# Attention over 16 heads of width 8: from four batches of spread queries to tiles of two batches with block diagonal keys

### What does this kernel compute?

```python
# x: (64, 64, 128); B=64 batches, S=64 tokens, D=128
x = x + xattn(ctx_1024, layernorm(x), ...)   # first attention: 8 heads of 64
h = layernorm(x)                             # input of the second part
hn = _layernorm(h, ln1_g, ln1_b)
q = (hn @ wq + bq).reshape(b, s, 16, 8).transpose(0, 2, 1, 3)
k = (hn @ wk + bk).reshape(b, s, 16, 8).transpose(0, 2, 1, 3)
v = (hn @ wv + bv).reshape(b, s, 16, 8).transpose(0, 2, 1, 3)
scores = einsum('bhqd,bhkd->bhqk', q, k) / sqrt(8)
o = einsum('bhqk,bhkd->bhqd', softmax(scores), v).transpose(0, 2, 1, 3).reshape(b, s, 128)
h = h + (o @ wo + bo)
hn2 = _layernorm(h, ln2_g, ln2_b)
idx = argmax(hn2 @ gate_w + gate_b)          # one of 8 experts per token
out = x + h + (relu(hn2 @ w1[idx] + b1[idx]) @ w2[idx] + b2[idx])
```

### What does the change do?

A slot of the second stage becomes a tile of two batches (128 tokens), and the stage has 32 slots. Queries are used as projected: the stationary operand of a score matmul is 32 partitions (four heads) by 64 queries of one batch, and the moving operand is 32 partitions by 256 columns, four heads by 64 keys, block diagonal. POOL makes those keys, one multiplication with a mask of heads per group, and the 16 DMAs per group are gone. The eight score matmuls of a tile lie on four row quarters and two column halves of the array, in two parts of four. The scores of a tile fill two banks (`bank01`, 1024 columns) and its transposes two others (`bank23`), and neither pair alternates. Values take 16 matmuls with 64 stationary columns and 18 moving ones. The copies of Q and K go from DVE to ACT.

```diff
+        bank01 = ctx.enter_context(nc.psum_tensor("bank01", [P, 1024], F32))
+        bank23 = ctx.enter_context(nc.psum_tensor("bank23", [P, 1024], F32))
...
-            def spread_heads(g, par):
-                sp.wait_ge(qk_done, g + 1)
-                apart(sp)
-                wait(sp, f_s_psum, GB * (g - 1))
-                src = qT[par].rearrange("p (b q) -> p b q", b=GB)
-                dst = qh[par].rearrange("p (b h q) -> p b h q", b=GB, h=FH)
-                for h in range(FH):
-                    pp = slice(FD * h, FD * h + FD)
-                    sp.dma_start(dst[pp, :, h, :], src[pp]).then_inc(qh_in[par], 16)
...
+            def key_blocks(g, par):
+                pool.wait_ge(qk_done, g + 1)
+                wait(pool, f_s_psum, 2 * (g - 1))
+                apart(pool)
+                pool.tensor_tensor(kbd[par].rearrange("p (b j k) -> p b j k", b=GB, j=QUADS),
+                                   kT[par].rearrange("p (b j k) -> p b j k", b=GB, j=1)
+                                   .to_broadcast([P, GB, QUADS, S]),
+                                   cst[:, C_HH:C_HH + 4].rearrange("p (b j k) -> p b j k", b=1, k=1)
+                                   .to_broadcast([P, GB, QUADS, S]), ALU.mult).then_inc(kbd_ready, 1)
...
             def slot2(i, j):          # ScalarE
+                s, g, par = FU * i + j, 2 * i + j // 2, j // 2
+                if j % 2 == 0 and valid(g + 1, GROUPS):
+                    qk_copy(g + 1, 1 - par)
+                    v_copy(g + 1, 1 - par)
+                if j % 2 == 1 and valid(g + 2, GROUPS):
+                    hnT_copy(g + 2, par)
+                if valid(s, TILES):
                     f_exps(s, j % 2)
+                if valid(s - 1, TILES):
+                    oT_copy(s - 1, (j - 1) % 2)
+                if valid(s - 2, TILES):
+                    gT_copy(s - 2, j % 2)
+                if valid(s, TILES):
+                    f_pT(s, j % 2)
...
             def slot2(i, j):          # VectorE
+                s, g, par = FU * i + j, 2 * i + j // 2, j // 2
+                if valid(s, TILES):
                     f_row_max(s, j % 2)
+                if valid(s - 1, TILES):
+                    f_norm(s - 1, (j - 1) % 2)
+                if valid(s - 2, TILES):
+                    b_apply(s - 2, j % 2)
+                if j % 2 == 0 and valid(g + 2, GROUPS):
+                    a_apply(g + 2, par)
+                if j % 2 == 1 and valid(g + 3, GROUPS):
+                    a_stats(g + 3, 1 - par)
+                if valid(s - 1, TILES):
+                    a_need[0] = 2 * i + (j - 1) // 2 + 1
+                    xf_add(s - 1)
+                    b_stats(s - 1, (j - 1) % 2)
+                if valid(s - 2, TILES):
+                    lg_copy(s - 2)
...
-            def f_scores_quad(s, par, b, q, a):
-
-                for k in range(2):
-                    n = b * FH + 4 * a + 2 * k
-                    last = pe.matmul(bS[q][:, (2 * a + k) * S:(2 * a + k + 1) * S], qh[par][:, n * S:(n + 2) * S],
-                                     kT[par][:, b * S:(b + 1) * S], start=True, stop=True)
-                if a == QUADS - 1:
-                    last.then_inc(f_s_psum, 1)
+            def f_scores_half(s, g, par, tt, part):
+
+                if part == 0:
+                    pe.wait_ge(qk_done, g + 1)
+                    pe.wait_ge(kbd_ready, g + 1)
+                    wait(pe, f_sub, s)
+                else:
+                    pe.wait_ge(f_s_half, s + 1)
+                for r in (2 * part, 2 * part + 1):
+                    rp = slice(32 * r, 32 * r + 32)
+                    for b in range(2):
+                        n = 2 * tt + b
+                        last = pe.matmul(bS[r % 2][64 * b:64 * b + 64, part * QUADS * S:(part + 1) * QUADS * S],
+                                         qT[par][rp, n * S:(n + 1) * S],
+                                         kbd[par][rp, n * QUADS * S:(n + 1) * QUADS * S], start=True, stop=True)
+                last.then_inc(f_s_psum if part else f_s_half, 1)
...
+            def f_transposes(s, q):
                 pe.wait_ge(f_exp, s + 1)
                 wait(pe, f_pT_done, s)
+                for c in range(8):
+                    last = pe.transpose(bk[2 + c // 4][:, (c % 4) * P:(c % 4 + 1) * P],
+                                        df[q][:, c * P:(c + 1) * P], ident)
+                last.then_inc(f_pT_psum, 1)
+
+            def f_values(s, g, par, tt, q):
                 pe.wait_ge(f_pT_done, s + 1)
                 pe.wait_ge(v_done, g + 1)
                 wait(pe, f_on, s)
                 wait(pe, f_oT_done, s)
+                wait(pe, gT_done, s - 1)
+                for c in range(8):
+                    for b in range(2):
+                        m, n = PAIR_AT[c], 2 * tt + b
+                        last = pe.matmul(bk[6][64 * b:64 * b + 64, m * VW:(m + 1) * VW],
+                                         pT[q][:, c * P + 64 * b:c * P + 64 * b + 64],
+                                         vb[par][:, (8 * n + m) * VW:(8 * n + m + 1) * VW], start=True, stop=True)
                 last.then_inc(f_o_psum, 1)
...
             def slot2(i, j):          # TensorE
+                s, g, par = FU * i + j, 2 * i + j // 2, j // 2
+                if valid(s - 1, TILES):
+                    old = j % 2 == 0
+                    f_values(s - 1, g - 1 if old else g, (par + old) % 2, (j - 1) % 2, (j - 1) % 2)
+                if j % 2 == 0 and valid(g + 1, GROUPS):
+                    qk(g + 1, 1 - par)
+                    v(g + 1, 1 - par)
+                if j % 2 == 1 and valid(g + 2, GROUPS):
                     h_transposes(g + 2, par)
+                if valid(s + 1, TILES):
+                    nxt = (g + 1, 1 - par) if j % 2 else (g, par)
+                    f_scores_half(s + 1, nxt[0], nxt[1], (j + 1) % 2, 0)
+                if valid(s - 1, TILES):
+                    on_transpose(s - 1, (j - 1) % 2)
+                if valid(s + 1, TILES):
+                    f_scores_half(s + 1, nxt[0], nxt[1], (j + 1) % 2, 1)
+                if valid(s - 2, TILES):
+                    g_transpose(s - 2, j % 2)
+                if valid(s, TILES):
+                    f_transposes(s, j % 2)
+                if valid(s - 1, TILES):
+                    wo(s - 1, (j - 1) % 2)
+                if valid(s - 2, TILES):
+                    gate(s - 2, j % 2)
```

More of the change, by code:

```diff
@@ L41 @@
 NOWHERE = float(1 << 20)
-VW = 34
+VW = 18
+FU = 4
+FITER = TILES // FU
+PAIR_AT = (0, 1, 4, 5, 2, 3, 6, 7)
 C_ID, C_COS, C_SIN, C_TRI, C_HH = 0, 128, 192, 256, 384
@@ L50 @@
 R_N = 8 + E
-K_G1, K_B1, K_BQ, K_BK, K_BV0, K_BV1, K_G2, K_B2, K_MB1 = range(9)
+K_G1, K_B1, K_BQ, K_BK, K_BV, K_G2, K_B2, K_MB1 = range(8)
 K_N = K_MB1 + E * FC
@@ L114, in build @@
         kvT = [sb(f"kvT{i}", [P, GB * P]) for i in range(2)]
-        qbd = [[sb(f"qbd{i}_{p}", [P, GB * P]) for p in range(PAIRS)] for i in range(2)]
+        qbd_all = sb("qbd_all", [P, 2 * PAIRS * GB * P])
+        qbd = [[qbd_all[:, (PAIRS * i + p) * GB * P:(PAIRS * i + p + 1) * GB * P] for p in range(PAIRS)]
+               for i in range(2)]
         kk_all = sb("kk_all", [P, 2 * PAIRS * GB * P])
@@ L126, in build @@
         prT = [sb(f"prT{i}", [P, 512]) for i in range(2)]
-        nmax = [sb(f"nmax{i}", [P, 8]) for i in range(2)]
-        esum = [sb(f"esum{i}", [P, 8]) for i in range(2)]
-        rsum = [sb(f"rsum{i}", [P, 8]) for i in range(2)]
+        nmax = [sb(f"nmax{i}", [P, FH]) for i in range(2)]
+        esum = [sb(f"esum{i}", [P, PAIRS]) for i in range(2)]
+        rsum = [sb(f"rsum{i}", [P, FH]) for i in range(2)]
         uT = [sb(f"uT{i}", [P, XH * P]) for i in range(2)]
@@ L134, in build @@
         qT = [pw[:, i * GB * S:(i + 1) * GB * S] for i in range(2)]
-        qh = [sb("qh0", [P, GB * FH * S]), kk_all]
         kT = [pw[:, (2 + i) * GB * S:(3 + i) * GB * S] for i in range(2)]
-        vb = [sb(f"vb{i}", [P, GB * QUADS * VW]) for i in range(2)]
-        df = kvn
-        on = [sb(f"on{i}", [P, S]) for i in range(2)]
+        kbd = [sb(f"kbd{i}", [P, GB * QUADS * S]) for i in range(2)]
+        vb = [sb(f"vb{i}", [P, GB * 8 * VW]) for i in range(2)]
+        df = [qbd_all[:, i * FH * S:(i + 1) * FH * S] for i in range(2)]
+        pT = uT
+        on = [sb(f"on{i}", [P, P]) for i in range(2)]
         oT = [sb(f"oT{i}", [P, P]) for i in range(2)]
@@ L177, in build @@
         sorted_rows = nc.dram_tensor("sorted_rows", [BLOCKS * P, ROW], F32).ap()
-        bk = [psum(f"bank{i}") for i in range(8)]
+        bank01 = ctx.enter_context(nc.psum_tensor("bank01", [P, 1024], F32))
+        bank23 = ctx.enter_context(nc.psum_tensor("bank23", [P, 1024], F32))
+        bk = [bank01[:, 0:512], bank01[:, 512:1024], bank23[:, 0:512], bank23[:, 512:1024]]
+        bk += [psum(f"bank{i}") for i in range(4, 8)]
         consts_in = sem("consts_in")
@@ L269, in build @@
         v_done = sem("v_done")
-        qh_zero = sem("qh_zero")
```

(125 more changed lines are left out.)

99 lines of the change are left out of this document (19 added, 80 removed).

### Where does the old version spend its time?

One profiled execution on the slowest core, in us unless ns is written; L12 is line 12 of the kernel. 1 busy time (PEld: TensorE's weight loads), 2 busy tenths in 40 slices (PEclk: granted clock), 3 DMA queues, 4 the chain that ended last, 5 costly groups with the idle time before them and its releaser, 6 DMA issues.

```text
span 987.9 us, 18461 instructions
## 1 busy us (share of the span) xinstructions
PE 817.4 (83%) x5023; PEld 728.5 (74%) x5024; DVE 462.9 (47%) x1474; ACT 409.0 (41%) x1274; POOL 352.0 (36%) x516
## 2 busy tenths in 40 slices
PE   3899989999999995599999999999999964078884
PEld 2677777787778773589898989889888852067774
DVE  1544555555555543245555555554554333035453
ACT  1565565556565652133333343432443220034442
POOL 5554454444454435012222222222221124723332
PEclk9999999999999998575767676775776557589998
DMA  3349000000000000000000000000000001222220
GB/s 136 119 166 230 17 11 11 12 20 11 11 11 0 1 1 1 9 6 7 7 6 7 6 6 5 5 5 5 5 5 7 1 1 56 105 83 73 67 67 17
DMA packets 27897, 32.54 MB, mean 33 GB/s; under 512 B 13252, under 2 KB 23367, under 8 KB 27216
## 3 DMA queue, kind: packets, MB, share of 16 engines
q1 hardware_dynamic: 25072, 25.73, 9.6%
q0 software_dynamic: 2784, 6.32, 1.9%
HBM read 18.49 MB, written 11.90 MB: 31 GB/s over the span
## 4 chain that ended last, share of the span: by engine, by line
PE 64%; issue 12%; DVE 8%; ACT 4%; DVEq 4%; POOL 3%; SPq 1%; DMA 1%; POOLq 0%; ACTq 0%
PE bank L1176 16%; PE bank L1197 9%; PE bank L1119 6%; PE bank L1186 5%; PE bank L1096 4%; PE bank L1111 4%; DVEq L338 3%; ACT oT L675 3%; PE bank L1104 3%; PE bank L1084 2%; PE bank L1085 2%; PE bank L1087 2%; PE bank L1088 2%; POOL pr L479 2%; PE bank L1157 1%
## 5 line engine op out<-in xcount | busy, mean ns | idle before, releaser
L592 ACT ACTIVATE pr<-bank,nmax 128x128 f32<-128x128 f32 x256 | 90.7, 366 | 89.6 <-DVE nmax L767 89.6
L667 ACT ACTIVATE prT<-bank 128x512 f32<-128x512 f32 x64 | 38.2, 597 | 200.3 <-PE bank L1186 200.3
L1197 PE MATMUL bank<-vb,prT 128*128 128x34 f32 x512 | 93.9, 340 | 28.0 <-ACT oT L675 27.3
L1197 PEld LDWEIGHTS bank<-vb,prT 128*128 128x128 f32 x512 | 88.2, 259 | 37.6 <-ACT prT L667 37.1
L1176 PE MATMUL bank<-pw,qh 128*128 128x64 f32 x512 | 100.5, 345 | 9.5 <-DMA qh<-pw 9.5
L1176 PEld LDWEIGHTS bank<-pw,qh 128*128 128x128 f32 x512 | 99.1, 276 | 10.0 <-DMA qh<-pw 9.9
L479 POOL TENSOR_TENSOR pr<-pr,rsum 128x512 f32<-128x512 f32 x64 | 66.6, 1041 | 110.7 <-DVE rsum L788 110.7
L1176 PE MATMUL bank<-pw,kk_all 128*128 128x64 f32 x512 | 102.0, 345 | 0.0
L1176 PEld LDWEIGHTS bank<-pw,kk_all 128*128 128x128 f32 x512 | 100.5, 278 | 0.0
L859 DVE TENSOR_REDUCE nmax<-bank 128x8 f32<-128x512 f32 x64 | 44.2, 691 | 107.6 <-PE bank L1176 107.6
L1186 PE MATMUL bank<-cst,pr 128*128 128x128 f32 x256 | 92.5, 366 | 0.0
(11 more groups left out here) (163 smaller groups left out, 1737.9 us busy)
## 6 DMA issues: line engine op xcount, KB each, us to landing
sorted_rows<-fillb SPq DMA_DIRECT2D x39, 128.5 KB, 8.9
kvraw<-kv_rows SPq DMA_DIRECT2D x16, 256.0 KB, 2.7
qbd<-sorted_rows SPq DMA_DIRECT2D x27, 128.5 KB
x<-x_tiles SPq DMA_DIRECT2D x1, 2048.0 KB, 8.2
w1s<-moe_w SPq DMA_DIRECT2D x1, 2048.0 KB, 8.5
w2s<-moe_w SPq DMA_DIRECT2D x1, 2048.0 KB, 13.7
qh<-pw SPq DMA_DIRECT2D x128, 8.0 KB
kk_all<-pw SPq DMA_DIRECT2D x128, 8.0 KB
```

Source lines behind the costliest of these rows:

```text
L592: last = act.activation(pr[q][:, p * P:(p + 1) * P], bS[q][:, p * P:(p + 1) * P], ACT.Exp, bias=nmax[q][:, p:p + 1], accum_out=esum[q][:, ...
L1197: last = pe.matmul(bk[3][:, a * VW:(a + 1) * VW], prT[q][:, a * P:(a + 1) * P], vb[par][:, n * VW:(n + 1) * VW], start=True, stop=True)
```

### How fast was the old version?

| what | value |
|---|---|
| median of 3 runs | 990.77 us (987.82 to 997.27) |
| profiled execution, its own time and span | 990.17 us, 987.9 us |
| first score matmul of the second stage | 405.0 us from the span's start |
| first instruction of the routing behind it (DVE, L961) | 811.8 us |
| 500 to 550 us: PE, PEld, DVE, ACT, POOL busy | 46.92, 44.93, 26.09, 18.77, 13.89 us |
| granted TensorE clock, 50 to 400 us | 0.97 |
| granted TensorE clock, 500 to 550 and 700 to 750 us | 0.67 and 0.70 |

### What was predicted before the run?

Second attention, paced by TensorE's instructions, then by a serial cycle per tile: 8.5 us per tile, 272 for 32, plus 14 of tail, from near 394 to near 680 us instead of 812. About 132 us saved: 860 us, range 825 to 905.

### Faster or slower?

New time over old: 0.8977, so faster.

The kernel takes 889.14 us (888.33 to 892.06, 10 runs) against 989.76 us for the kernel before beside it: a ratio of 0.8977, 95% interval 0.8955 to 0.8998. About 100 us went.

What follows compares the result with a forecast made beforehand.

Steps and rivals of the forecast that it cites:

- The main cause of the gain: Second attention: TensorE paces, priced per instruction; a tile's scores take about 1.9 us at half clock instead of 6.1.
- The second part: Second attention, values: they become 32 half-width instructions per tile, estimated at 2.2 us at half clock.
- The start: Start of the second attention: 16 DMAs go, POOL's key blocks need about 2 us, stage starts near 394 us.
- The way to the slower side: Second attention: quarter-array f32 matmuls don't overlap; scores 7.7 us, tile about 16, 1080 us in all; slower given 0.04.
- the time of a tile: Second attention: 8.5 us per tile of two batches with a mixed clock, 272 us for 32 tiles.
- The cycle at half clock: Second attention: the serial cycle of one tile, summed to 9 us at half clock; TensorE's own work 8.5.
- serial chain: Second attention: row maximum, subtraction, exponential (about 1.25, 1.25, 1.1 us) in series before transposes, copy, values, next projections.
- The cycle at full clock: Second attention: the serial cycle of one tile, summed to 6.5 us at full clock; TensorE's own work some 4.8.
- The clock: Second attention: a mixed clock was assumed, giving 8.5 us per tile between 6.5 at full and 9 at half.

### Why was the prediction right in direction and 29 us too low?

Forecast 860 us (825 to 905), measured 889.14: inside the range, with 100 us saved where 132 were forecast.

**The main cause of the gain** was named: the second stage was paced by TensorE's instructions with 128x128 stationary operands, which cost about the same whether 34, 64 or 128 columns move (at half clock 0.21, 0.19 and 0.21 us each, by the starts). A tile of two batches had 32 such score instructions at 5.9 us (half clock); it now has 16, four at a time on separate pieces of the array (two row quarters by two column halves), at 2.1 us. The scores' busy time fell from 202.5 to 68.2 us, and the stage from 407 to 316 us. With 20 of the 32 score instructions left out of the kernel before, and nothing else touched, the kernel took 926.1 us instead of 993.9, so 68 us went. With the scores of the changed kernel all put on one row quarter, eight of them took 1.90 us instead of 1.06.

**The second part**, the values in half-width pieces, was taken as 2.2 us per tile at half clock and takes 1.83, against 3.4 before. With full-width pieces put back the values took 3.43 us and the kernel 903.0 us. Here twice the instructions take about half the time, so the price goes by the width of the stationary operand and not by the count alone.

**The start** was right in kind: 16 DMAs gave way to one multiplication of 1.89 us. The first scores came at 396.1 us (forecast 394), 8.9 us earlier.

**The way to the slower side**, quarters of the array that don't overlap, with 7.7 us of scores per tile, did not happen: they take 2.1.

**The step that failed is the time of a tile, 8.5 us, which was 9.62.** Over the 31 steps between tiles that is 35 us, and the stage ends at 712.0 us instead of 680 (it starts 2 us later than forecast, and its first and last tiles add 5 us less than the forecast had). The time of a tile was put together from a serial cycle and a clock, and the cycle was mis-sized:

- *The cycle at half clock* was put at 9 us and is 10.05 ((9.38 + 10.71) / 2). The forecast took the greater of TensorE's own work (8.5) and a serial chain through DVE and ACT (9). In the trace TensorE's work comes to about 9.0, and waits of 1.0 stand on top of it. The work: transposes 1.7 instead of 1.5, scores 2.1 instead of 1.9, values 1.8 instead of 2.2, small products and projections 3.4 instead of 2.9. The waits: 0.5 us per tile for ACT's copy (18.5 us in all) and 1.04 us in every second tile for DVE's subtraction (19.5 us in all).
- *The cycle at full clock* was put at 6.5 us. The one step of the stage wholly at full clock, in a slot that projects, took 7.06. In the slots that don't project a higher clock gave nothing: such a step took 9.38 us at a granted clock of 0.66, and as long at half, because the scores then waited 2.07 us for DVE instead of 1.04. DVE stood behind the residual addition, which waits for the output product, 4.5 us per tile, and only then turned to the finished scores. With the row maximum moved ahead of that addition these steps fell to about 6.2 us at a clock of 0.73, and the kernel took 837.0 us (819.7 to 842.5). The forecast had the serial chain but not this place in DVE's order.
- *The clock* was taken nearly right. 8.5 between 6.5 and 9 is one tile in five at full clock, or a mean clock of 0.58; 0.56 was granted. On the forecast's own steps this is 0.1 us per tile, some 4 of the 35 us. The cycle holds the other 31 or so, an estimate.

The clock matters more between kernels than in the miss. The kernel before had 0.64 in this stage. From steps of 7.06 and 10.05 us, 0.65 in the kernel after would give steps of about 8.9 us and some 20 us less in all, an estimate. A run points the same way: with one useless matmul of about 1 us more per pair of tiles, up to some 14 us of work, the stage was granted 0.64 and the kernel took 883.6 us, 5 less. With the row maximum moved, the stage's clock was 0.65. Of the 52 us gained there, about 11 came with the clock alone, some 17 with the order alone, and 21 where both act together. Apart from one run that filled TensorE's gap, every variant of the changed kernel was granted 0.64 or 0.65, and why is not known.

### What carries over to other kernels?

Where f32 matmuls move few columns against a full stationary operand, the moving columns hardly matter: count the instructions and the width of their stationary operands. Price them from the timeline by the starts of consecutive ones at the same clock; means per instruction include time in the pipeline. Splitting the array so that several small matmuls run at once is worth most there, and after it look at once for the engine whose program order puts ready work behind something that waits. A step's waits on other engines don't shrink with TensorE's clock, so add a tile's work and its waits for each level of the clock apart. When judging a variant of a kernel whose clock changes level, compare its pattern at one level before comparing times. Here the scores on one row quarter made a tile 1.7 us longer at half clock, some 50 us over the stage (an estimate), and the kernel only 18 us longer, at a granted clock of 0.65 instead of 0.56.

### What did the runs show of the hardware that was not expected?

The granted clock did not follow TensorE's load. All rows are the second stage of the profiled execution, with the median time of the kernel; the busy share is itself raised by a low clock.

| kernel | granted clock | PE busy share | time, us |
|---|---|---|---|
| before (405 to 812) | 0.64 | 92% | 989.8 |
| after (396 to 712) | 0.56 | 85% | 889.1 |
| after, one more matmul in a gap (396 to 710) | 0.52 | 93% | 900.4 |
| after, one more matmul outside a gap (396 to 710) | 0.64 | 82% | 883.6 |
| after, scores on one row quarter (396 to 710) | 0.65 | 86% | 906.8 |
| after, values with full-width pieces (396 to 710) | 0.64 | 89% | 903.0 |
| after, row maximum moved ahead (396 to 660) | 0.65 | 90% | 837.0 |

In the kernel after, the clock stayed at half (1.2 GHz) from 442 to 534 us, while the same two tiles' pattern ran with TensorE busy for 82.2 of the 92 us, and then rose without a change in the pattern. Windows of 4 us (columns as in the windows above):

```profile
524.00:528.00 4.00, 4.00 (x25) 2.26 (x25) 1.06 (x6) 1.48 (x3) 2.65 (x6) 0.50 0.00 0
528.00:532.00 4.00, 3.54 (x40) 3.38 (x39) 2.29 (x6) 1.02 (x1) 0.73 (x2) 0.50 0.00 0
532.00:536.00 4.00, 4.00 (x38) 2.23 (x36) 2.79 (x8) 2.23 (x5) 1.21 (x1) 0.71 0.00 0
536.00:540.00 4.00, 2.97 (x47) 2.60 (x47) 1.57 (x5) 2.18 (x4) 3.11 (x7) 1.00 0.00 0
540.00:544.00 4.00, 2.23 (x19) 0.82 (x17) 3.12 (x9) 1.62 (x2) 1.26 (x4) 0.64 0.00 0
```

The Trainium skill (TensorE: Matmul & The Clock Gate, What's actually happening) says that the throttled state is the default and activity releases it. The two levels are seen here. But the variant with more work in the gap was granted 0.52, less than the kernel without it, so a stage's load alone does not tell its clock. What did decide it stays open.
